# Macaron block on eight cores: weight projections, gate rows and y results moved over other PSUM banks and steps

## The chip, the cores and the metric

One Trainium2 chip, eight cores. Each core runs the same program on one sequence of 512 tokens and reads its own copy of all weights from HBM. No data passes between cores. The metric is the device time in microseconds of the slowest core. Engine names are those of the profile: PE (TensorE matmul), PEld (its weight loads), DVE (VectorE), ACT (ScalarE), POOL (GpSimd), SP (SyncE, which issues nearly all DMAs; ACT can issue some too).

## The reference, cut to what matters

With `x` of shape (8, 512, 128), the block is

```
x = x + 0.5 * ffn(layernorm(x))
x = x + attention(layernorm(x))
x = x + 0.5 * ffn(layernorm(x))

ffn(x):   probs = softmax(x @ gate_w.T + gate_b)            # 8 experts
          gate  = probs where expert is one of the top 2, else 0
          h_e   = relu(x @ w1[e] + b1[e])                   # 128 -> 512
          y_e   = h_e @ w2[e] + b2[e]                       # 512 -> 128
          out   = sum_e gate[:, e] * y_e                    # all 8 experts are computed
```

The attention is a linear one: eight heads of 16, keys and queries expanded to their second-order Taylor features, state and key sum contracted with the queries, quotient, output projection. All is float32 in and out.

## The kernel before, in words

**Arithmetic.** A float32 product is made of three fp32r matmuls: each operand is split in a rounded part (hi) and a rest (lo), and hi*hi, hi*lo and lo*hi are added in PSUM (`three`, L759 to L761, for y; L780, L781, L785 for z). Weights are split once, in the first FFN, and stay in SBUF for the second. ACT makes the hi part (`round_part`, L631), DVE the lo part of w1 (`split_part`, L1239), POOL the lo part of w2 (L503).

**Layout.** Tokens are the columns. Expert blocks are listed in `BLOCKS`: a block is one expert over both halves of the tokens (512 columns) or over one half (256). `ORDER` joins the blocks of the two FFNs; `q` counts blocks, 13 in the first FFN and 13 in the second. Each FFN is cut in 32 units `u` of equal matmul work. In unit `u` PE runs `mm1(u)` (z = w1 * x, into one of three z banks), then whatever `misc` puts at this unit, then `mm2(u - 3)` (y += w2 * h). Between the two, ACT rounds the relu of z (`round_h`, L581) and DVE makes its rest (`split_h`, L1115). Every engine walks the same units in the same order, so a wait in `misc` holds up all matmuls behind it.

**Projection of w1.** The last input row of each w1[e] holds no weight of its own any more: the normalised x is made to carry a constant one there, and the bias is put in that row. So w1[e] is multiplied on PE by a constant matrix first (`project_weights(e)`, L890, two float32 passes over 512 columns), and its result is read from PSUM by ACT and DVE. `PROJECT_UNIT` says at which unit, `projected(e)` in which PSUM bank. Before, that is `y[:, 1]` for e = 1, `Q` for e = 0, 2, 3, 4 and `M` for e = 5, 6, 7. `HI_UNIT` says when ACT rounds part n (part 2e is w1[e], part 2e + 1 is w2[e]), `POOL_LO` when POOL makes its rest. A second user of a bank waits until DVE has read the first (`w_lo`).

**Gates.** Logits on PE, softmax and top 2 in some 20 small DVE operations (`shift_logits`, `first_expert`, `second_expert`, `gate_values`), then `transpose_gates` on PE: plain float32 matmuls with the identity put the unsplit gates at partitions 32 to 39 of `M` (L868), and transposes put their split form at partitions 0 to 15 (L870). ACT copies both to SBUF (`copy_gT`, L615, L617). The unsplit form goes to DRAM and comes back spread over 128 partitions, one row by one DMA, in a ring of three (`gate_rows` of SP, L411, L417). For the blocks in `SELECTED` the DMA would be too late; their row is made by a matmul with a selection matrix (`gate_row`, L903, into `Q`) and an ACT copy (`copy_row`, L623). `gate_y(q)` on DVE (L1137) multiplies y by the gate row; POOL adds (`add_gated`, L511). There are three routes: first FFN, second FFN first half, second FFN second half.

**y banks.** `Y_BANK` gives blocks 0 to 2 banks 0, 1, 2 and from then on banks 0 and 1 in turn; bank 2 is `N`, which the attention uses too.

**Start.** SP issues x's first half, the bias, part 0 (w1[0]), x's second half, small inputs, then the other parts. PE runs a few matmuls on a constant (`keep_busy`, L1067), transposes the bias (L829), projects w1[0], transposes the two halves of the normalised x (L838). DVE takes the statistics of both halves (L1143), then normalises both (L1168).

## Time and profile before

| | us |
|---|---|
| median of three runs | 163.81 (163.61 to 164.62) |
| the profiled execution, its own time | 163.91 |
| its span on the slowest core (core 4) | 162.2 |
| spans of the other cores | 157.3 to 159.1 |
| PE busy on core 4 | 144.9 (89%) |
| DVE / ACT / POOL busy on core 4 | 99.2 / 70.6 / 47.9 |
| chain of work that ended last, share by engine | PE 72%, DVE 15%, ACT 4%, issue 3%, DMA 3% |

The execution's time is 1.7 us more than the longest span. The page of a profile gives busy times by engine, the span in 40 slices, the chain of waits followed back from the last instruction, and the costliest groups of instructions. Rows of other views are listed further down. A row of the order of time reads: start, duration, engine, line, operation, output <- inputs, shape, count of merged instructions, and in brackets how long the engine was idle before it and who ended that wait.

### The profile page before, as it was taken

How to read it: one execution, taken by the hardware profiler on the slowest of the kernel's cores; microseconds unless marked ns; L12 is line 12 of the kernel's file. 1: busy time of each engine (PE TensorE's matmuls, PEld its weight loads, DVE VectorE, ACT ScalarE, POOL GpSimd, SP SyncE). 2: the span in 40 equal slices, each digit the busy share in tenths (PEclk: the TensorE clock that was granted, in tenths of full speed). 3: DMA queues.
4: the chain of work that ended last, by engine and by line, in shares of the span. 5: the costliest groups of instructions: out<-in, count | busy, mean ns of one | idle time of the engine just before them, and what ended most of it. 6: DMA issues, size and time to landing. Idle time of an engine off the chain costs nothing.

```text
span 162.2 us, 2895 instructions; the slowest of 8 cores (157.3 to 162.2 us)
## 1 busy us (share of the span) xinstructions
PE 144.9 (89%) x1053; PEld 121.1 (75%) x1053; DVE 99.2 (61%) x252; ACT 70.6 (44%) x143; POOL 47.9 (30%) x73
## 2 busy tenths in 40 slices
PE   7649978499999999979896999999896899999993
PEld 7448764367787899979884679768895698878992
DVE  1494784313658677695478473896779447566452
ACT  3035743535766457433572426334342444444410
POOL 3263633003173576531673001000311011131130
PEclk9996999957999999999999999999999999999999
DMA  1699860132011012101000000001000123200201
GB/s 50 155 270 268 231 211 0 40 83 74 0 34 32 4 32 67 43 32 27 0 0 4 0 4 0 6 1 58 8 4 0 19 68 110 69 27 5 32 0 65
DMA packets 10131, 8.65 MB, mean 53 GB/s; under 512 B 1462, under 2 KB 8318, under 8 KB 10118
## 3 DMA queue, kind: packets, MB, share of 16 engines
q1 hardware_dynamic: 10034, 8.45, 19.5%
q8 instruction: 8, 0.13, 0.3%
q14 instruction: 5, 0.04, 0.1%
q10 hardware_dynamic: 84, 0.03, 0.1%
HBM read 8.16 MB, written 0.29 MB: 52 GB/s over the span
## 4 chain that ended last, share of the span: by engine, by line
PE 72%; DVE 15%; ACT 4%; issue 3%; DMA 3%; SPq 1%; POOL 0%; DVEq 0%; ACTq 0%
PE y L759 7%; PE y L760 7%; PE y L761 7%; PE z L780 6%; PE z L785 6%; PE z L781 6%; DVE hl L1115 3%; DMA x<-in_x 3%; PE DEN L785 2%; PE DEN L780 2%; PE DEN L781 2%; ACT hh L581 2%; PE z L759 2%; DVE xn L1168 2%; PE M L890 2%
## 5 line engine op out<-in xcount | busy, mean ns | idle before, releaser
L1115 DVE SCALAR_TENSOR_TENSOR hl<-z,hh 128x512 fp32r<-128x512 f32 x46 | 31.6, 689 | 28.7 <-ACT hh L581 28.3
L581 ACT ACTIVATE hh<-z 128x512 fp32r<-128x512 f32 x46 | 27.4, 597 | 37.2 <-PE z L785 37.1
L759 PE MATMUL y<-hh,w2h 128*128 128x256 f32 (+1 forms) x100 | 32.7, 327 | 0.0
L511 POOL TENSOR_TENSOR acc<-acc,gy 128x256 f32<-128x256 f32 (+1 forms) x18 | 16.7, 927 | 48.1 <-DVE gy L1137 48.1
L760 PE MATMUL y<-hl,w2h 128*128 128x256 f32 (+1 forms) x100 | 30.2, 302 | 0.0
L761 PE MATMUL y<-hh,w2l 128*128 128x256 f32 (+1 forms) x100 | 30.1, 301 | 0.0
L780 PE MATMUL z<-xTh,w1h 128*128 128x256 f32 (+1 forms) x76 | 23.2, 322 | 0.0
L781 PE MATMUL z<-xTh,w1l 128*128 128x256 f32 (+1 forms) x76 | 22.5, 313 | 0.0
L759 PEld LDWEIGHTS y<-hh,w2h 128*128 128x128 f32 x100 | 18.8, 188 | 2.0 <-issue 0.9
L760 PEld LDWEIGHTS y<-hl,w2h 128*128 128x128 f32 x100 | 18.9, 189 | 1.7 <-issue 0.9
L761 PEld LDWEIGHTS y<-hh,w2l 128*128 128x128 f32 x100 | 18.8, 188 | 0.9
L1115 DVE SCALAR_TENSOR_TENSOR hl<-DEN,hh 128x512 fp32r<-128x512 f32 x18 | 12.4, 690 | 10.6 <-ACT hh L581 10.4
L785 PE MATMUL z<-xTl,w1h 128*128 128x256 f32 (+1 forms) x76 | 18.8, 313 | 0.0
L503 POOL TENSOR_TENSOR w2l<-stage,w2h 128x512 fp32r<-128x512 f32 x8 | 10.3, 1283 | 22.4 <-ACT w2h L631 22.4
L581 ACT ACTIVATE hh<-DEN 128x512 fp32r<-128x512 f32 x18 | 10.8, 598 | 13.6 <-PE DEN L785 13.4
L780 PEld LDWEIGHTS z<-xTh,w1h 128*128 128x128 f32 x76 | 15.0, 197 | 1.4 <-issue 0.6
L781 PEld LDWEIGHTS z<-xTh,w1l 128*128 128x128 f32 x76 | 15.0, 198 | 0.8
L457 POOL TENSOR_TENSOR rstd<-var,mhalf 128x2 f32<-128x2 f32 x6 | 4.2, 705 | 36.0 <-DVE var L1159 31.6
L785 PEld LDWEIGHTS z<-xTl,w1h 128*128 128x128 f32 x76 | 12.8, 198 | 0.8
L1137 DVE SCALAR_TENSOR_TENSOR gy<-y,b2c,gate 128x256 f32<-128x256 f32 (+1 forms) x21 | 11.4, 542 | 3.0 <-PE y L761 2.8
L780 PE MATMUL DEN<-xTh,w1h 128*128 128x256 f32 (+1 forms) x28 | 8.9, 334 | 0.0
L781 PE MATMUL DEN<-xTh,w1l 128*128 128x256 f32 (+1 forms) x28 | 8.5, 320 | 0.0
(212 smaller groups left out, 250.0 us busy)
## 6 DMA issues: line engine op xcount, KB each, us to landing
stage<-in_w SPq DMA_DIRECT2D x16, 256.0 KB, 6.9
gate<-gates_dr SPq DMA_DIRECT2D x14, 128.0 KB, 2.9
gate<-gates_dr SPq DMA_DIRECT2D x6, 256.0 KB, 3.2
x<-in_x SPq DMA_DIRECT2D x2, 128.0 KB, 3.6
out<-x SPq DMA_DIRECT2D x2, 128.0 KB, 1.7
phq<-in_wkv SPq DMA_DIRECT2D x1, 128.0 KB, 4.7
phq<-in_wq SPq DMA_DIRECT2D x1, 64.0 KB, 5.0
wo<-in_wo SPq DMA_DIRECT2D x1, 64.0 KB, 4.7
```

Source lines behind the costliest of these rows:

```text
L457: pool.tensor_tensor(rstd[:, chunks(o % NH)], var[:, chunks(o % NH)], mhalf[:, :], ALU.pow).then_inc(rstd_ready, 1)
L503: pool.tensor_tensor(part_lo[n][rows], stage[rows, n, :], part_hi[n][rows].bitcast(F32), ALU.subtract).then_inc(w_lo[n], 1)
L511: pool.tensor_tensor(acc[:, tokens(q)], acc[:, tokens(q)], gy[:, q % 2, 0:width(q)], ALU.add).then_inc(acc_done, 1)
L581: act.activation(hh[:, v % RING, :], z_of(v), ACT.Relu).then_inc(h_hi, 1)
L759: pe.matmul(out, a_hi, b_hi, start=start, stop=False)
L760: pe.matmul(out, a_hi, b_lo, start=False, stop=False)
L761: return pe.matmul(out, a_lo, b_hi, start=False, stop=stop)
L780: pe.matmul(out[:, cc * w:(cc + 1) * w], w1h[:, e, col], x_hi, start=(cc == 0), stop=False)
L781: pe.matmul(out[:, cc * w:(cc + 1) * w], w1l[:, e, col], x_hi, start=False, stop=False)
L785: mm = pe.matmul(out[:, cc * w:(cc + 1) * w], w1h[:, e, col], x_lo, start=False, stop=(cc == len(cols) - 1))
L1115: dve.scalar_tensor_tensor(hl[:, v % RING, :], z_of(v), 0.0, hh[:, v % RING, :].bitcast(F32), ALU.max, ALU.subtract).then_inc(h_lo, 1)
L1137: dve.scalar_tensor_tensor(out, y_of(q), b2c[:, e:e + 1], gate[:, q % ROW_RING, 0:width(q)], ALU.add, ALU.mult).then_inc(gy_done, 1)
```

## The change

It does these things:

- **Start.** Part 0 is issued by ACT as its first instruction; SP goes from the bias straight to x's second half. Two more groups of two `keep_busy` matmuls stand after the first projection and after the first transposes.
- **Projections.** `projected(e)` is now Q, y[:, 1], N, Q, M, Q, M, Q for e = 0 to 7, and the projections stand at units 1, 2, 5, 9, 11, 13, 15 (before 1, 2, 4, 6, 9, 12, 15). The rounding on ACT and the rests on POOL follow. e = 4 and e = 5 wait for the copies of the gates and of the gate rows that use the same banks.
- **y banks.** Blocks rotate over three banks in both FFNs. Two waits for the attention's use of `N` are added.
- **Gate rows.** They are made for two blocks at once, at units 8 (first FFN), 4 and 14 (second), before 7, 8 and 4, 5, 13, 13. The two blocks of the first pair have the same expert, so one matmul of 512 columns serves; the others are two matmuls into one bank. One ACT copy of 512 columns into a tile of its own, `row_pair`, follows.
- **Gate transposes.** The split and the unsplit gates lie in one tile of 40 columns with zeros between (`gates_hl`), so that one transpose per 128 tokens gives both. It stands at units 7, 3 and 13 (before 6, 3, 12). ACT copies the split form first, then the unsplit one.

The diff, with unchanged lines left out:

```diff
@@ -86,7 +86,7 @@
...
-Y_BANK = [(0, 1, 2)[q] if q < 3 else (q + 1) % 2 for q in range(len(ORDER))]
+Y_BANK = [(q - FIRST_OF[q >= FIRST_OF[1]]) % 3 for q in range(len(ORDER))]
 def z_bank(v):
@@ -114,24 +114,22 @@
...
-LATE_ROWS = {0: 7, 1: 8, FIRST_OF[FFN2]: 4, FIRST_OF[FFN2] + 4: 13}
-SELECTED = (0, 1, FIRST_OF[FFN2], FIRST_OF[FFN2] + 1, FIRST_OF[FFN2] + 4, FIRST_OF[FFN2] + 5)
+PAIRS = (0, FIRST_OF[FFN2], FIRST_OF[FFN2] + 4)
+PAIR_UNITS = (8, 4, 14)
+LATE_GATES = {2: 12}
+SELECTED = tuple(q + i for q in PAIRS for i in range(2))
...
-def row_unit(q):
-    return LATE_ROWS.get(q, last_unit(q) + LAG - 1)
-def selected_before(q):
-    return sum(p < q for p in SELECTED)
+def pair_of(q):
+    return SELECTED.index(q) // 2
 def gate_unit(q):
-    return max(LATE_ROWS.get(q, 0) + 1, last_unit(q) + LAG + 1)
+    row = PAIR_UNITS[pair_of(q)] + 1 if q in SELECTED else LATE_GATES.get(q, 0)
+    return max(row, last_unit(q) + LAG + 1)
 def route_of(q):
@@ -161,9 +159,9 @@
...
-PROJECT_UNIT = {1: 1, 2: 2, 3: 4, 4: 6, 5: 9, 6: 12, 7: 15}
-HI_UNIT = {1: 1, 2: 2, 3: 3, 4: 3, 5: 4, 6: 5, 7: 6, 8: 7, 9: 9, 10: 10, 11: 12, 12: 13, 13: 14, 14: 16, 15: 17}
-POOL_LO = {1: 1, 3: 3, 5: 5, 7: 7, 9: 9, 11: 12, 13: 14, 15: 17}
+PROJECT_UNIT = {1: 1, 2: 2, 3: 5, 4: 9, 5: 11, 6: 13, 7: 15}
+HI_UNIT = {1: 1, 2: 2, 3: 4, 4: 3, 5: 7, 6: 6, 7: 9, 8: 10, 9: 11, 10: 12, 11: 13, 12: 14, 13: 15, 14: 16, 15: 17}
+POOL_LO = {1: 1, 3: 4, 5: 7, 7: 9, 9: 12, 11: 14, 13: 16, 15: 18}
 def need(eng, sem, count):
@@ -228,12 +226,12 @@
...
-        lg, lg2, ex, first, second, gates = (
-            sb(n, [P, TC, E]) for n in ("lg", "lg2", "ex", "first", "second", "gates"))
+        lg, lg2, ex, first, second = (sb(n, [P, TC, E]) for n in ("lg", "lg2", "ex", "first", "second"))
...
-        gates_hl = sb("gates_hl", [P, TC, 2, E], F32R)
+        gates_hl = sb("gates_hl", [P, TC, QUAD + E], F32R)
...
+        row_pair = sb("row_pair", [P, 2, TH])
@@ -312,6 +310,7 @@
...
+        gates_padded = sem("gates_padded")
@@ -361,7 +360,7 @@
...
         def projected(e):
-            return y[:, 1, :] if e == 1 else Q_bank if e < 5 else M[:, :]
+            return (Q_bank, y[:, 1, :], N[:, :], Q_bank, M[:, :], Q_bank, M[:, :], Q_bank)[e]
         def source_of(n):
@@ -397,6 +396,7 @@
...
             def load_part(n):
+                assert n > 0
@@ -424,7 +424,6 @@
...
-            load_part(0)
@@ -483,6 +482,7 @@
...
+            pool.memset(gates_hl[:, :, 2 * E:QUAD].bitcast(F32), 0.0).then_inc(gates_padded, 1)
@@ -612,15 +612,16 @@
...
+                act.activation(gTs[:, c.start * P:c.stop * P], M[0:2 * E, 0:(c.stop - c.start) * P], ACT.Copy).then_inc(gT_ready, 1)
...
-                act.activation(gTs[:, c.start * P:c.stop * P], M[0:2 * E, 0:(c.stop - c.start) * P], ACT.Copy).then_inc(gT_ready, 1)
-            def copy_row(q):
-                act.wait_ge(row_full, selected_before(q) + 1)
-                need(act, gy_done, q - ROW_RING + 1)
-                act.activation(gate[:, q % ROW_RING, 0:width(q)], Q_bank[:, 0:width(q)], ACT.Copy).then_inc(row_ready, 1)
+            def copy_rows(i):
+                act.wait_ge(row_full, i + 1)
+                if i > 0:
+                    act.wait_ge(gy_done, PAIRS[i - 1] + 2)
+                act.activation(row_pair[:, :, :].rearrange("p a t -> p (a t)"), Q_bank, ACT.Copy).then_inc(row_ready, 1)
             def round_part(n):
@@ -695,13 +696,13 @@
...
-                    for q in range(len(ORDER)):
-                        if ffn_of(q) == f and row_unit(q) == u and q in SELECTED:
-                            copy_row(q)
+                    for i, q in enumerate(PAIRS):
+                        if ffn_of(q) == f and PAIR_UNITS[i] == u:
+                            copy_rows(i)
...
-                        if u == 6:
+                        if u == 7:
@@ -723,9 +724,10 @@
...
-                        if u == 12:
+                        if u == 13:
...
+            act.dma_start(stage[:, 0, :], w1_d[0, :, :]).then_inc(w_loaded[0], 16)
@@ -793,8 +795,10 @@
...
-                    if q == 1:
-                        pe.wait_ge(w_lo[2], 1)
+                    if q in (1, 2):
+                        pe.wait_ge(w_lo[2 * q], 1)
+                    if q == FIRST_OF[FFN2] + 2:
+                        pe.wait_ge(on_ready, 2)
@@ -810,7 +814,7 @@
...
-                    pe.wait_ge(gT_ready, len(ROUTES))
+                    pe.wait_ge(gT_plain, len(ROUTES))
@@ -864,11 +868,10 @@
             def transpose_gates(r):
...
+                if r == 0:
+                    pe.wait_ge(gates_padded, 1)
...
-                    pe.matmul(M[QUAD:QUAD + E, (c - c0) * P:(c - c0 + 1) * P], gates[:, c, :], ident[:, :], start=True, stop=True)
-                for c in range(c0, c1):
-                    mm = pe.transpose(M[0:2 * E, (c - c0) * P:(c - c0 + 1) * P],
-                                      gates_hl[:, c, :, :].rearrange("p n e -> p (n e)").bitcast(F32), ident[:, :])
+                    mm = pe.transpose(M[0:QUAD + E, (c - c0) * P:(c - c0 + 1) * P], gates_hl[:, c, :].bitcast(F32), ident[:, :])
...
             def project_weights(e):
@@ -881,35 +884,42 @@
...
+                    pe.wait_ge(xT_lo, LN1 + 2)
+                elif e == 3:
...
+                elif e == 4:
+                    pe.wait_ge(gT_plain, 1)
...
-                    pe.wait_ge(gT_ready, 1)
-                elif e != 1:
-                    pe.wait_ge(w_lo[2 * (e - 1)], 1)
+                    pe.wait_ge(row_ready, 1)
+                elif e > 5:
+                    pe.wait_ge(w_lo[2 * (e - 2)], 1)
...
-            def gate_row(q):
-                if q == 0:
-                    pe.wait_ge(w_lo[8], 1)
+            def gate_rows(i):
+                q = PAIRS[i]
...
-                if q == 0:
+                if i == 0:
+                    pe.wait_ge(w_lo[6], 1)
...
-                if q == FIRST_OF[FFN2]:
-                    pe.wait_ge(den_floored, TC)
-                need(pe, row_ready, selected_before(q))
-                pe.matmul(Q_bank[:, 0:width(q)], pick[:, ORDER[q][1], :], gTs[:, tokens(q)],
-                          start=True, stop=True).then_inc(row_full, 1)
+                    pe.matmul(Q_bank, pick[:, ORDER[q][1], :], gTs[:, :], start=True, stop=True).then_inc(row_full, 1)
+                else:
+                    if i == 1:
+                        pe.wait_ge(den_floored, TC)
+                    else:
+                        pe.wait_ge(row_ready, i)
+                    for n in range(2):
+                        mm = pe.matmul(Q[:, n, :], pick[:, ORDER[q + n][1], :], gTs[:, tokens(q)], start=(n == 0), stop=(n == 1))
+                    mm.then_inc(row_full, 1)
             def centre_weights():
...
-                pe.wait_ge(w_lo[2 * (E - 1)], 1)
-                pe.wait_ge(gT_ready, 1)
+                pe.wait_ge(w_lo[2 * (E - 2)], 1)
...
             def keys_values(g):
@@ -918,7 +928,7 @@
...
-                    pe.wait_ge(row_ready, selected_before(FIRST_OF[FFN2]))
+                    pe.wait_ge(w_lo[2 * (E - 1)], 1)
@@ -1024,13 +1034,13 @@
...
-                for q in range(len(ORDER)):
-                    if ffn_of(q) == f and row_unit(q) == u and q in SELECTED:
-                        gate_row(q)
+                for i, q in enumerate(PAIRS):
+                    if ffn_of(q) == f and PAIR_UNITS[i] == u:
+                        gate_rows(i)
...
-                    if u == 6:
+                    if u == 7:
@@ -1050,13 +1060,13 @@
...
-                        pe.wait_ge(gT_ready, 2)
+                        pe.wait_ge(gT_plain, 2)
...
-                    if u == 12:
+                    if u == 13:
@@ -1072,7 +1082,9 @@
...
+            keep_busy(2)
...
+            keep_busy(2)
@@ -1083,6 +1095,7 @@
...
+            pe.wait_ge(gy_done, FIRST_OF[FFN2])
@@ -1121,9 +1134,11 @@
...
-                    dve.wait_ge(row_ready, selected_before(q) + 1)
+                    dve.wait_ge(row_ready, pair_of(q) + 1)
+                    row = row_pair[:, SELECTED.index(q) % 2, :]
...
+                    row = gate[:, q % ROW_RING, 0:width(q)]
@@ -1134,7 +1149,7 @@
...
-                dve.scalar_tensor_tensor(out, y_of(q), b2c[:, e:e + 1], gate[:, q % ROW_RING, 0:width(q)],
+                dve.scalar_tensor_tensor(out, y_of(q), b2c[:, e:e + 1], row,
...
             def statistics(o):
@@ -1225,12 +1240,13 @@
...
-                dve.tensor_tensor(gates[:, c, :], ex[:, c, :], first[:, c, :], ALU.mult).then_inc(route_step, 1)
+                need(dve, gT_full, r)
+                plain = gates_hl[:, c, QUAD:QUAD + E].bitcast(F32)
+                dve.tensor_tensor(plain, ex[:, c, :], first[:, c, :], ALU.mult).then_inc(route_step, 1)
...
-                need(dve, gT_full, r)
-                dve.tensor_copy(gates_hl[:, c, 0, :], gates[:, c, :]).then_inc(gates_rounded, 1)
+                dve.tensor_copy(gates_hl[:, c, 0:E], plain).then_inc(gates_rounded, 1)
...
-                dve.tensor_tensor(gates_hl[:, c, 1, :], gates[:, c, :], gates_hl[:, c, 0, :].bitcast(F32),
+                dve.tensor_tensor(gates_hl[:, c, E:2 * E], plain, gates_hl[:, c, 0:E].bitcast(F32),
...
             def split_part(n):
```

## Rows read from the trace of the kernel before

**Rows 1.** Span and mean granted clock of two cores
```profile
core 4: 162.2 us, clock 0.966
core 5: 157.4 us, clock 1.000
```

**Rows 2.** Busy us by stretch, core 5 (engines, clock, DMA share, GB/s)
```profile
39.00:65.00 26.00, 26.00 (x183) 23.28 (x182) 17.91 (x32) 15.11 (x28) 15.90 (x17) 1.00 0.14 37
118.50:126.00 7.50, 5.38 (x41) 4.47 (x40) 4.05 (x12) 2.83 (x7) 0.72 (x1) 1.00 0.08 26
126.00:150.00 24.00, 24.00 (x137) 20.79 (x136) 14.87 (x23) 10.49 (x18) 4.80 (x5) 1.00 0.19 48
```

**Rows 3.** The same by stretch, core 4
```profile
12.00:14.50 2.50, 2.50 (x14) 2.50 (x14) 0.86 (x5) 1.05 (x2) 0.00 (x0) 0.50 0.92 270
32.60:38.70 6.10, 6.10 (x15) 4.26 (x15) 1.57 (x3) 2.08 (x5) 1.28 (x1) 0.50 0.30 71
```

**Rows 4.** Waits of PE, core 5 (us in total, times, longest)
```profile
PE Q L903 <- DVE w1l L1239: 2.2, 1, 2.2
...
PE Q L890 <- DVE w1l L1239: 1.7, 2, 1.1
...
PE M L868 <- DVE gates_hl L1233: 1.4, 1, 1.4
...
PE Q L903 <- ACT gate L623: 0.7, 1, 0.7
```

**Rows 5.** The start in order of time, core 5
```profile
1.71 0.42 SPq L402 DMA_DIRECT2D stage<-in_w  x1
2.16 1.28 ACT L592 ACT_TABLE_LOAD   x1 [2.16 <-POOL b_col L485]
2.17 0.43 SPq L428 DMA_DIRECT2D x<-in_x  x1
...
6.42 0.49 DVE L1143 BATCH_NORM_STATS2 stats<-x 128x6 f32<-128x128 f32 x2 [2.17 <-DMA x<-in_x]
...
8.26 2.16 DVE L1168 TENSOR_SCALAR xn<-x,mv,rstd 128x127 f32<-128x127 f32 x2 [0.17 <-POOL rstd L457]
...
11.34 0.37 PE L780 MATMUL z<-xTh,w1h 128*128 128x256 f32 x1
```

**Rows 6.** The same on core 2
```profile
4.99 0.49 DVE L1143 BATCH_NORM_STATS2 stats<-x 128x6 f32<-128x128 f32 x2 [1.10 <-DMA x<-in_x]
...
9.90 0.36 PE L780 MATMUL z<-xTh,w1h 128*128 128x256 f32 x1
```

**Rows 7.** PE in the first FFN in order of time, core 5
```profile
25.03 1.04 PE L868 MATMUL M<-ident,gates 128*8 128x128 f32 x8
26.00 0.60 PE L870 MATMUL M<-ident,gates_hl 128*16 128x128 f32 x4
26.36 0.36 PE L759 MATMUL y<-hh,w2h 128*128 128x256 f32 x1
...
27.15 0.39 PE L780 MATMUL z<-xTh,w1h 128*128 128x512 f32 x1
```

**Rows 8.** DVE in the same stretch, core 5
```profile
22.05 0.19 DVE L1233 TENSOR_TENSOR gates_hl<-gates,gates_hl 128x32 fp32r<-128x32 f32 x1
```

**Rows 9.** PE, SP and DVE at the third route, second FFN, core 5
```profile
120.42 0.60 PE L868 MATMUL M<-ident,gates 128*8 128x128 f32 x4 [1.38 <-DVE gates_hl L1233]
...
122.69 0.38 PE L903 MATMUL Q<-gTs,pick 16*128 16x256 f32 x1
...
124.09 0.39 PE L759 MATMUL y<-hh,w2h 128*128 128x256 f32 x1
...
121.78 0.29 SPq L411 DMA_DIRECT2D gates_dr<-gTp  x1
...
129.74 0.48 DVE L1137 SCALAR_TENSOR_TENSOR gy<-y,b2c,gate 128x256 f32<-128x256 f32 x1
```

**Rows 10.** DMA issues of gate rows (count, KB each, us to landing)
```profile
gate<-gates_dr SPq DMA_DIRECT2D x14, 128.0 KB, 2.9
```

## The prediction

> **What bounds the kernel now.** I read the spans of all cores first. The slowest core, 4, takes 162.2 us at a mean clock of 0.966; core 5 takes 157.4 at full clock [rows 1]. The busy time by stretch says why: core 4 ran at half clock, 1.2 GHz instead of 2.4, from 12.0 to 14.5 us and from 32.6 to 38.7 [rows 3]. Both stretches are full of matmuls, so they cost half their length, 1.25 + 3.05 = 4.3 us of the 4.8 between the cores. The second begins just after PE has stood still in front of L903, a wait of 2.2 us, here read on core 5 [rows 4].
>
> So I look at the undisturbed core 5 for the order of work, and add the clock afterwards. On it PE is busy for 26.00 of 26.00 us from 39 to 65 and 24.00 of 24.00 from 126 to 150, but only 5.38 of 7.50 from 118.5 [rows 2]. The kernel is bound by PE, except where PE waits in its own order. The list of PE's waits names these places: L903 (first gate row) and L890 (projections) for a DVE split of w1 out of the same bank, L868 (gate transposes) for DVE's gate values, L903 again for ACT's copy of the row before [rows 4]. That is 2.2 + 1.7 + 1.4 + 0.7 = 6.0 us. The start is a chain and not PE work: x's second half lands at 6.42, the first z matmul begins at 11.34 [rows 5].
>
> **The change, part by part, on core 5.**
>
> *Start.* The second half of x is issued 0.46 us earlier (2.17 against 1.71) since part 0 leaves SP's queue [rows 5]. From its statistics to the first z matmul it takes 4.92 us on core 5 and 4.91 on core 2, where the half landed at 4.99 [rows 5, 6]: whatever x gains, the first matmul gains. The gain lies between 0.46 (issue only, if the engines still move part 0 first) and 1.9 (core 2's landing less 0.46: 4.53 against 6.42). Part 0 now starts at ACT's first instruction, while SP issues x's first half, so it is under way earlier and x shares the engines with it rather than stands behind it. I take 1.3, nearer to core 2, which shows that x can come 1.4 us earlier even with part 0 ahead. On ACT nothing is behind the DMA before the table load at 2.16, which waits for POOL anyway [rows 5]; if its issue took longer than that, the bias chain slips, which is not on this path. The first half of x may land later by up to its share; its statistics have 2 us of room. The extra `keep_busy` matmuls lie in waits for x and cost nothing.
>
> Here a rule stands against me. In the Trainium skill, "DMA: Bandwidth & Descriptors", section "Issuing engines are not separate DMA queues", DMAs from different engines run on the same 16 engines and interleave, and a second issuer saves only the issuing time. By that the gain would be the lower bound. Core 2's row shows landing times apart from issue times, so I keep the middle and count the bound as a rival.
>
> *Projections and first gate row.* Putting e = 2 in N and moving e = 3 from unit 4 to 5, e = 4 from 6 to 9 removes the waits of L890, 1.7, and the pair at unit 8 that of L903, 2.2 [rows 4]. What is late next? I followed the units with these durations: a unit of PE is two passes of 0.79 (mm2 from 26.36 to 27.15) or less, DVE needs 0.6 to 0.7 per split and all routing is done at 22.05 + 0.19 [rows 7, 8]. Unit 7 then begins at about 22.6 on PE, its transposes at 23.3, when the gates have been ready for 1 us; the rows' matmul at 25.2 finds the copy done at 24.5, since ACT now makes the split copy first; e = 4 at 27.1 finds the second copy done at 25.1. Each has 0.7 us of room or more, so 3.9 goes, with a lower bound of half of it, 2.0, if DVE with one less pause cannot keep up. The weights' own rest parts on POOL come at most two units later than now and are needed four units after the round.
>
> *Gate transposes.* Without L868 PE saves 25.03 to 26.00 = 0.97 in the first route [rows 7] and half of that in each of the others (two tiles instead of four): 0.97 + 0.5 + 0.5 = 2.0. The wider transpose moves the same 128 rows; I take the cost of L870, and bounds of 0 and 0.97 lost again.
>
> *Gate rows.* In the third route the two rows take PE 122.69 to 124.09 = 1.40, of which 0.7 is the wait for ACT [rows 4, 9]. As a pair without a wait they take about 0.5, two matmuls of 0.2 and a gap: 0.9 saved. The other two pairs save one gap and one small matmul each, 0.3: together 1.5. ACT copies 512 columns at once, hidden beside PE's unit.
>
> *Third route one unit later.* PE stood 1.38 us before L868 at 120.42 [rows 9]; one unit of about 1.4 later the gates are ready as PE comes. 1.4 saved, at least 1.0 if DVE slips. The cover is thin elsewhere: the unsplit gates are written to DRAM only after the split copy, at the same absolute time as now, 121.78, while PE is 3 us ahead. The first loaded row landed 1.4 + 2.9 us later [rows 9, 10], at 126.1; DVE wants it at 129.74 less about 3, 126.7 [rows 9]. If it comes late, DVE waits, and PE has three units of slack before it notices. Zero, up to 0.5.
>
> *y banks.* Three instead of two let the pair be gated later; no wait on a y bank is among PE's waits, so they give 0. Two added waits (attention, second FFN) are on things long done.
>
> **Sum.** 1.3 + 3.9 + 2.0 + 1.5 + 1.4 = 10.1 us. Core 5 goes from 157.4 to 147.3, and with the 1.7 around the span (163.91 less 162.2) to 149.0. The slowest core now pays 4.3 for half clock. The wait that preceded the long stretch goes, and the fillers shorten the idle time ahead of the short one, but not all of it; I leave one short stretch, 1.25: 150.2. That is against the profiled 163.91; the median, 163.81, is 0.1 lower, so 150.1.
>
> **Rivals.** (a) *x no earlier*: 0.46 instead of 1.3 gives 151.0. For it: the landing at 6.42 on core 5, right behind part 0, and the rule above. (b) *The clock still falls for long on one core*: 4.3 instead of 1.25, 153.2. For it: core 4's stretches; against: the pause that went ahead of the longer one goes. (c) *DVE takes the place of the bank waits*: 2.0 of the 3.9 remain, and the third route's stall stays at 1.0, 153.1. For it: between 16 and 22 us DVE has routing and splits without pause. (d) *The stalls only move*, the change doing nothing it says but the smaller instruction count: the PE wait for DVE then appears ahead of the next L890, and 2.0 + 1.5 are saved less the later gates: 160 to 163, or no change if clock falls as well. (e) *Slower*: the clock. With three y banks, three z banks and projections in four banks, PE's stream could break into small pauses after which it stays at 1.2 GHz. Place: first FFN, 12 to 68 us; price: half of each us. Saved are 10.1, so it decides once the slowest core spends over 20 us more at 1.2 GHz than the 8.6 of now; 34 us in all give 149.0 + 17 = 166. Against: PE was fully busy at clock 1.00 for 26 us while it rotated three z banks and two y banks [rows 2]. The Trainium skill, "TensorE: Matmul & The Clock Gate", section "A second HAM failure mode: psum-queue depth-cycling", tells of a kernel whose clock swung between the levels as it cycled through banks.
>
> **Chances.** Forecast 0.55, (a) 0.12, (b) 0.14, (c) 0.11, (d) 0.05, (e) 0.03. The range runs from 148.0 (x as on core 2 and less clock loss: 0.6 and 1.25 off, some 148) to 154.5, (b) and (c) with the lower bound of the start; it leaves out (d), (e) and about a tenth of the rest. Changes below 1% can't be told from none here. Faster by over 1% is all but (e) and half of (d): 0.93; same 0.03; slower 0.04.
>
> **What would show it.** Right: no wait for w1l among PE's waits at L890 and at the row matmul; x's second half landing by 5.5 on most cores; L868's group gone, about 0.4 us of transposes per route; PE busy over 95% from first z matmul to 60 us; granted clock at least 0.98 on every core. Wrong: a new wait of PE for `hl` or `gTp` in units 5 to 9, DVE waiting for the gate-row DMA at the third route, or a half-clock stretch over 3 us.

## The result, and the profile after

The changed kernel takes 150.45 us (median of four executions, 149.77 to 166.6), the kernel before beside it 163.97 (163.61 to 164.62). The ratio is 0.915, 95% interval 0.909 to 0.921: 8.5% faster. In the one execution of 166.6 us the four cores of one die had a granted clock of 0.83 to 0.87; the comparison leaves it out. The forecast was 150.1, range 148.0 to 154.5. So the number held. What stands behind it held for the most part, with one term sized too small, one chain judged off the path, and one term of low clock that stood for something else.

The profiled execution took 150.34 us. First the spans and granted clocks of its cores, to be held against [rows 1]:

```profile
core 0: 148.1 us, clock 1.000
core 1: 146.6 us, clock 0.996
...
core 3: 148.6 us, clock 1.000
...
core 5: 146.7 us, clock 1.000
```

(Cores 2, 4, 6 and 7: 146.4 to 146.7.) No core has a low mean clock any more, and the spans, 157.3 to 162.2 us before, now lie between 146.4 and 148.6. Two cores, 0 and 3, are still 1.4 and 1.9 us longer than core 5.

The page of the slowest core, 3, with the busy time of PE, and the chain that ended last by engine and by line:

```profile
PE 138.9 (93%) x1044; PEld 118.7 (80%) x1044; DVE 98.6 (66%) x252; ACT 70.2 (47%) x140; POOL 48.2 (32%) x74
...
PE 74%; issue 11%; DVE 7%; DMA 3%; ACT 1%; POOL 1%; SPq 0%; DVEq 0%; POOLq 0%
PE y L762 6%; PE y L763 6%; PE y L761 6%; PE z L782 6%; PE z L787 6%; PE z L783 6%; PE N L761 3%; PE N L762 3%; PE N L763 3%; PE Q L897 3%; DMA b1c<-in_b 3%; PE DEN L787 3%; PE DEN L782 3%; PE DEN L783 3%; PE y L1077 2%
```

PE is busy for 138.9 us where it was 144.9, and DVE's share of the chain fell from 15% to 7%. New in the chain is `DMA b1c<-in_b`, the load of the bias; the x load has gone from it.

PE's waits on core 5, the core of the prediction's sum (us in total, times, longest), which answer to [rows 4]:

```profile
PE N L967 <- DVE stage L1279: 1.5, 2, 1.2
...
PE DEN L833 <- DMA b1c<-in_b: 0.7, 1, 0.7
```

All four waits of [rows 4] are gone: neither the projections (L897 now) nor the gate rows (L907, L914) nor the gate transposes (L874) wait for anything. What is left belongs to the attention, which the change does not touch, and to the start. The stretch after the first z matmul is full (busy us of PE, PEld, DVE, ACT and POOL, then clock, DMA share, GB/s; core 5):

```profile
9.90:60.00 50.10, 50.10 (x316) 42.22 (x314) 36.07 (x85) 31.34 (x59) 24.56 (x32) 1.00 0.47 101
```

Then the gates of the first and third route on core 5, in order of time, to be held against [rows 7, 9]:

```profile
20.40 0.19 DVE L1249 TENSOR_TENSOR gates_hl<-gates_hl 128x32 fp32r<-128x32 f32 x1
...
21.98 0.60 PE L874 MATMUL M<-ident,gates_hl 128*40 128x128 f32 x4
...
22.68 0.57 ACT L615 ACTIVATE gTs<-M 16x512 fp32r<-16x512 f32 x1
...
23.92 0.50 PE L907 MATMUL Q<-gTs,pick 16*128 16x512 f32 x1
...
112.44 0.18 DVE L1249 TENSOR_TENSOR gates_hl<-gates_hl 128x16 fp32r<-128x16 f32 x1
...
112.68 0.40 PE L874 MATMUL M<-ident,gates_hl 128*40 128x128 f32 x2
```

In the first route the gates are ready at 20.59, 1.39 before PE comes; the copy is ready at 23.25, 0.67 before the row matmul. In the third the gates are ready at 112.62 and PE comes at 112.68: no wait, and nothing to spare. The four transposes of the first route hold PE for 0.36 us (the next matmul starts at 22.34).

**Where the time went, core 5.** I put the same landmark of both kernels side by side, as the time by which the changed kernel is ahead:

```
landmark on PE                  before    after   ahead   gained in the piece
first z matmul                   11.34     9.90    1.44   1.44  start
centring of wkv, unit 18         49.12    41.85    7.27   5.83  first FFN
first transpose for LN2          94.25    86.96    7.29   0.02  attention
output projection of half 1     106.97    98.90    8.07   0.78  second route
second transpose for LN2        110.98   103.22    7.76  -0.31
logits, third route             112.78   105.01    7.77   0.01
end                             157.4    146.7    10.7    2.93  third route
```

**Where the rest of the slowest core's time lies.** From the first z matmul to the end, all eight cores of the changed kernel take 136.7 or 136.8 us. So nothing behind the first z matmul tells the slowest core from the others; all of it is the start. There the first z matmul comes at 9.60 to 10.02 on six cores, at 11.31 on core 0 and at 11.92 on core 3. Core 3's start, in order of time:

```profile
1.12 2.93 PE L1077 MATMUL y<-filler 128*128 128x128 f32 x12 [1.12 <-DVE filler L1396]
...
5.48 0.21 ACT L592 ACTIVATE b_col<-b1c 128x4 f32<-128x4 f32 x1 [2.04 <-DMA b1c<-in_b]
5.59 0.37 PE L833 MATMUL DEN<-ident,b1c 128*32 128x128 f32 x1 [1.55 <-DMA b1c<-in_b]
5.76 1.06 PE L1077 MATMUL y<-filler 128*128 128x128 f32 x4
...
6.62 1.91 PE L883 MATMUL Q<-ident,b_col 128*128 128x128 f32 x8
...
7.63 1.88 POOL L494 TENSOR_TENSOR pick<-ident 16x1024 fp32r<-16x1024 f32 x1
7.70 2.16 DVE L1183 TENSOR_SCALAR xn<-x,mv,rstd 128x127 f32<-128x127 f32 x2 [0.17 <-POOL rstd L456]
8.32 1.84 PE L897 MATMUL Q<-stage,less_last 128*128 128x512 f32 x2
...
10.21 0.60 ACT L632 ACTIVATE w1h<-Q 128x512 fp32r<-128x512 f32 x1 [3.93 <-PE Q L897]
...
11.92 0.37 PE L782 MATMUL z<-xTh,w1h 128*128 128x256 f32 x1
```

And core 5's:

```profile
4.16 0.49 DVE L1158 BATCH_NORM_STATS2 stats<-x 128x6 f32<-128x128 f32 x2 [3.09 <-DMA x<-in_x]
...
4.67 0.21 ACT L592 ACTIVATE b_col<-b1c 128x4 f32<-128x4 f32 x1 [1.23 <-DMA b1c<-in_b]
4.78 0.27 PE L833 MATMUL DEN<-ident,b1c 128*32 128x128 f32 x1 [0.73 <-DMA b1c<-in_b]
4.89 0.61 PE L1077 MATMUL y<-filler 128*128 128x128 f32 x4
...
5.04 0.48 DVE L1158 BATCH_NORM_STATS2 stats<-x 128x6 f32<-128x128 f32 x2
...
5.34 1.06 PE L883 MATMUL Q<-ident,b_col 128*128 128x128 f32 x8
...
6.23 1.02 PE L897 MATMUL Q<-stage,less_last 128*128 128x512 f32 x2
```

On core 3 the bias lands 0.8 us later and PE stands for 1.55 us. Behind that the same groups take 1.06 for 0.61, 1.91 for 1.06 and 1.84 for 1.02 us, which is what 1.2 GHz instead of 2.4 would give. PE was as slow ahead of the pause: the start fillers (`y<-filler`, one `keep_busy` matmul is two in the profile) take 2.93 us for twelve, on core 5 too, where eight matmuls of the same shape take 1.06 at full speed and 1.91 at half. So PE is slow from its first matmul on every core, and core 3 differs from core 5 in how late it comes up to speed. The granted clock of the view by stretch reads 1.00 for this time on core 3 (5.50 to 9.50), so here the durations tell what the clock column does not. x is not what is late: both pairs of xn are done at 9.86, before w1h is begun. The later landing alone is not it either: on core 7 the bias lands at 4.71 and the first z matmul is at 9.86, on core 0 at 4.86 and 11.31, with the groups behind it at 1.06, 1.91 and 1.85 us as on core 3.

### The profile page after: what moved, and what is told of

Same layout as the page of the kernel before. It is cut to its first block, busy times and chain, and to the rows that moved or that the text cites. A ratio compares the mean times of both kernels' runs of the same rounds, so it can differ in the third digit from the quotient of the medians.

```text
span 148.6 us, 2871 instructions; the slowest of 8 cores (146.4 to 148.6 us)
## 1 busy us (share of the span) xinstructions
PE 138.9 (93%) x1044; PEld 118.7 (80%) x1044; DVE 98.6 (66%) x252; ACT 70.2 (47%) x140; POOL 48.2 (32%) x74
## 4 chain that ended last, share of the span: by engine, by line
PE 74%; issue 11%; DVE 7%; DMA 3%; ACT 1%; POOL 1%; SPq 0%; DVEq 0%; POOLq 0%
PE y L762 6%; PE y L763 6%; PE y L761 6%; PE z L782 6%; PE z L787 6%; PE z L783 6%; PE N L761 3%; PE N L762 3%; PE N L763 3%; PE Q L897 3%; DMA b1c<-in_b 3%; PE DEN L787 3%; PE DEN L782 3%; PE DEN L783 3%; PE y L1077 2%
## 5 line engine op out<-in xcount | busy, mean ns | idle before, releaser
L761 PE MATMUL y<-hh,w2h 128*128 128x256 f32 (+1 forms) x72 | 24.4, 339 | 0.0
L782 PE MATMUL z<-xTh,w1h 128*128 128x256 f32 (+1 forms) x76 | 22.2, 311 | 0.0
L762 PE MATMUL y<-hl,w2h 128*128 128x256 f32 (+1 forms) x72 | 21.9, 305 | 0.0
L763 PE MATMUL y<-hh,w2l 128*128 128x256 f32 (+1 forms) x72 | 21.9, 304 | 0.0
L761 PEld LDWEIGHTS y<-hh,w2h 128*128 128x128 f32 x72 | 13.6, 188 | 1.8 <-issue 0.7
L762 PEld LDWEIGHTS y<-hl,w2h 128*128 128x128 f32 x72 | 13.6, 189 | 1.7 <-issue 1.1
L763 PEld LDWEIGHTS y<-hh,w2l 128*128 128x128 f32 x72 | 13.5, 188 | 0.7
L761 PE MATMUL N<-hh,w2h 128*128 128x256 f32 (+1 forms) x32 | 10.8, 337 | 0.0
L762 PE MATMUL N<-hl,w2h 128*128 128x256 f32 (+1 forms) x32 | 9.8, 308 | 0.0
L763 PE MATMUL N<-hh,w2l 128*128 128x256 f32 (+1 forms) x32 | 9.8, 307 | 0.0
```

The source lines that it names most:

```text
L761: pe.matmul(out, a_hi, b_hi, start=start, stop=False)
L762: pe.matmul(out, a_hi, b_lo, start=False, stop=False)
L763: return pe.matmul(out, a_lo, b_hi, start=False, stop=stop)
L782: pe.matmul(out[:, cc * w:(cc + 1) * w], w1h[:, e, col], x_hi, start=(cc == 0), stop=False)
```

## The experiments

My theory for the eight cores in common: four waits and some small matmuls of PE went, each at its own price. For the slowest core: its first z matmul is the later of two chains, bias to projected w1[0] and x to xT, and a pause for the bias keeps PE at the low clock. The rivals are given with each kernel. Expectations name cores and terms as in the prediction. The kernel before ran beside each: 164.13 us for the first four, 163.85 for the next four, 164.25 for 9 to 11, 164.57 for 12.

**1. Start as before** (part 0 goes back to SP, the rest of the change stays)

```
 sp: load x half 0; load bias
+    load part 0
     load x half 1
-act: load part 0
```

> The changed kernel with part 0 of the weights issued by SP between the bias and x's second half again; the added matmuls on the constant stay. Theory (on most cores the start is x's chain, on the two slowest cores it is the bias, which lands late beside part 0): the bias lands by 4 us again on every core, x's second half at 6.3 to 6.7 on most, so the first z matmul stands at 11.3 to 11.8 on nearly all cores; the span of the many rises from 146.6 to about 148.1, the slowest is about 148.5, and the time is 150.0 to 150.8, no change against 150.45. Rival (the start's part of the prediction held on the slowest core too): the slowest core loses 1.3 us and the time is about 151.8.

Measured: 152.18 us (150.78 to 152.35), ratio 0.927 (0.920 to 0.934). By the time the rival held (151.8). The profiled execution was the shortest, 150.78, with a longest span of 149.0. Its x's second half on core 2, in order of time:

```profile
7.37 0.49 DVE L1158 BATCH_NORM_STATS2 stats<-x 128x6 f32<-128x128 f32 x2 [2.91 <-DMA x<-in_x]
12.28 0.36 PE L782 MATMUL z<-xTh,w1h 128*128 128x256 f32 x1
```

With part 0 ahead of it, the statistics of x's second half began at 5.2 to 7.4 depending on the core, in the changed kernel at 4.7 to 5.9. The bias came at 3.45 to 3.9 instead of 4.3 to 5.5. So moving part 0 to ACT trades a late x for a less late bias. By the medians it is worth 1.7 us, but this trace shows only 0.4 of it (first z matmul at 12.28 against 11.92). In the three longer executions two to four cores had a mean clock of 0.989 and spans of 149.9 to 150.6. No trace of them was kept, so the other 1.3 us are not explained; low clock has a part in them.

**2. Bias ahead of part 0, both from ACT**

```
 sp: load x half 0
-    load bias
     load x half 1
 act:
+    load bias
     load part 0
```

> The changed kernel with the bias issued by ACT ahead of part 0, and x's second half next after the first on SP. Theory (the slowest cores wait for the bias and then pay with a slow clock in the projection): the bias lands below 4 us on all cores, the first z matmul stands at 9.5 to 10.0 on all, spans 146.0 to 146.8, time 148.2 to 148.6. Rival (x's landing sets the slowest cores): x's second half moves 0.46 us earlier at most, spans of the slowest fall by up to 0.5, time about 150.0. Rival (the two slow cores just get less of HBM, whichever transfer stands first): something else lands late there, time stays at 150.4.

Measured: 149.87 us (149.74 to 150.33), 0.915 (0.911 to 0.920). The bias was in time on every core (3.45 to 4.2), which is the half of the theory that held. But on cores 1 and 7 x's second half came at 6.3 and those two now end last, at 148.0. The time misses the 148.2 to 148.6 of the theory. Core 7:

```profile
6.29 0.49 DVE L1158 BATCH_NORM_STATS2 stats<-x 128x6 f32<-128x128 f32 x2 [2.05 <-DMA x<-in_x]
11.20 0.37 PE L782 MATMUL z<-xTh,w1h 128*128 128x256 f32 x1
```

**3. More start fillers**: `keep_busy(6)` to `keep_busy(11)`, so that PE does not pause ahead of a late bias.

> The changed kernel with 11 instead of 6 matmuls on the constant at the very start, so that PE has no pause while it waits for the bias. Theory (on the slow cores the pause of 1.5 us keeps the clock at 1.2 GHz through the first projection: its two passes take 1.84 us there and 1.02 elsewhere, the eight before them 1.91 us): both take about half, the first z matmul on the slow cores moves from 11.9 to 10.3, and the time falls to about 149.0. Rival (the landing of the bias alone sets it): nothing falls, 150.4, or up to 0.5 more where the fillers end after the bias has landed.

Measured: 149.68 us (149.38 to 152.05), 0.914 (0.909 to 0.919); spans 146.5 to 147.6. On core 3 the bias lands at 5.09, again later than on any other core, but the groups behind it run at full speed, as they do on all eight cores. The first z matmul is at 10.34:

```profile
5.09 0.21 ACT L592 ACTIVATE b_col<-b1c 128x4 f32<-128x4 f32 x1 [1.65 <-DMA b1c<-in_b]
...
6.48 1.06 PE L883 MATMUL Q<-ident,b_col 128*128 128x128 f32 x8
...
7.38 1.02 PE L897 MATMUL Q<-stage,less_last 128*128 128x512 f32 x2
```

With no pause and more matmuls ahead of it the doubled durations are gone. The run changes both at once. The starts of all profiled cores, 112 in fourteen kernels, tell more. The two projection passes were slow (1.28 to 1.92 us instead of 1.02 to 1.17) on 16 of the 24 cores with the longest waits for the bias (0.70 us and more), and on none of the 88 others. But a long wait does not always do it. Core 6 of experiment 7 waited as long as core 3 of the changed kernel and was at full speed at once:

```profile
5.59 0.27 PE L833 MATMUL DEN<-ident,b1c 128*32 128x128 f32 x1 [1.55 <-DMA b1c<-in_b]
...
6.15 1.06 PE L883 MATMUL Q<-ident,b_col 128*128 128x128 f32 x8
7.04 1.02 PE L897 MATMUL Q<-stage,less_last 128*128 128x512 f32 x2
```

So the wait for the bias makes a late rise of the clock likely; what decides it on a given core stays open. The fillers also stand ahead of the bias matmul where the bias is early, so less is won than the slowest core had lost: the first z matmul is at 9.7 to 10.9 on the eight cores, where six of the changed kernel had 9.6 to 10.0.

**4. The two added fillers of the change taken out**: without the `keep_busy(2)` behind the projection and behind the first transposes.

> The changed kernel without the two groups of matmuls on the constant that it added. Theory (they keep TensorE's clock up through the wait for x): at least one core falls to 1.2 GHz for 2 to 3 us near the first units, and the time rises by 0.5 to 1.3 to 151.0 to 151.7. Rival (the clock holds without them, since x comes earlier and the long pause at the first gate row is gone): 150.2 to 150.6, no change.

Measured: 150.82 us (150.09 to 150.95), 0.919 (0.912 to 0.927), which can't be told from the changed kernel. All clocks 0.998 or more, no slow stretch in the first FFN. The longest span (core 7, 149.2) was again a late bias (6.11). So with the new order of loads they are not what holds the clock. Whether they help where x is late is open: experiment 1 has them with the old order of loads, and no low clock in its trace. Nor are they free where the projection is late. From the copy w1h on ACT to the first z matmul it takes 1.7 us on cores 0 and 3 of the changed kernel (10.21 to 11.92 on core 3) and 1.4 on cores 0 and 4 here (9.98 to 11.36 on core 0), since eight matmuls less stand ahead of the last transposes. These 0.3 us are inside the spread that the bias gives the median.

**5. The new start alone, in the kernel before**

```
 sp: load x half 0; load bias
-    load part 0
     load x half 1
+act: load part 0
+    keep_busy(2)  (twice, as in the change)
```

> The kernel before with the new start alone: part 0 issued by ACT, two groups of two matmuls on the constant added. Theory (the start gives 1.4 to 1.7 us to the first z matmul on most cores, nothing to those where the bias lands late, and PE still pauses 2.2 us at the first gate row): spans of the undisturbed cores 155.7 to 156.2, one or two of eight still fall to 1.2 GHz near 30 to 38 us, time 161.5 to 163.5. Rival (the start's fillers are what keeps the clock up): no core under clock 0.99, slowest span below 158, time below 160.0.

Measured: 161.87 us (160.51 to 162.09), 0.987 (0.981 to 0.992). The start alone gives 2.0 us, and PE's waits in the first FFN stay (core 0: L903 2.2, L890 1.5). No core has the short stretch of low clock any more, which three cores of the kernel before had between 10 and 16 us. Behind the pause that ends at the gate row the clock still falls, on four cores where I had expected one or two, here on core 0 (columns as in [rows 2]):

```profile
28.00:36.00 8.00, 7.53 (x23) 5.14 (x24) 2.67 (x5) 3.52 (x8) 1.28 (x1) 0.79 0.76 94
```

The slowest core, 6, at 160.3, had this stretch and a late bias: a wait of 1.7 us, projection passes of 1.91 us and a first z matmul at 12.80.

**6. The projections alone, in the kernel before** (banks, units, and the steps of ACT and POOL that follow them)

```
-PROJECT_UNIT = {1: 1, 2: 2, 3: 4, 4: 6, 5: 9, 6: 12, 7: 15}
+PROJECT_UNIT = {1: 1, 2: 2, 3: 5, 4: 9, 5: 11, 6: 13, 7: 15}
...
-            return y[:, 1, :] if e == 1 else Q_bank if e < 5 else M[:, :]
+            return (Q_bank, y[:, 1, :], N[:, :], Q_bank, M[:, :], Q_bank, M[:, :], Q_bank)[e]
```

> The kernel before with only the projections' banks and units, and the rounding and rests that follow them, as changed; single gate rows, two y banks and both sets of gate transposes stay. Theory (PE stood 3.9 us for banks, and the pause ahead of the first gate row is what precedes the long stretch at 1.2 GHz): PE's waits at L890 and L903 for w1l vanish, an undisturbed core falls from 157.4 to 153.0 to 153.5, no core has the stretch near 32 to 38 us, slowest span 154.5 to 155.0 for the short one at the start, time 156.2 to 156.8. Rival (DVE takes the place of the bank waits): undisturbed cores stay above 155 with a new wait for DVE. Rival (the clock's fall has nothing to do with the pause): a core still has a stretch of 6 us at 1.2 GHz, slowest span above 156.5, time above 158.

Measured: 158.36 us (156.89 to 158.63), 0.966 (0.961 to 0.971). The waits for w1l are gone from PE's list; the two of the third route stay (core 0):

```profile
PE M L868 <- DVE gates_hl L1237: 1.4, 1, 1.4
...
PE Q L907 <- ACT gate L623: 0.7, 1, 0.7
```

No core has a low clock between 20 and 60 us, where core 4 of before had 6 us of it [rows 3]. That is the half of the theory that held. The time misses its 156.2 to 156.8, since the start is the old one and all eight cores have the short slow stretch, where three of the kernel before had it. Core 2, where x came as late as 7.79:

```profile
12.00:16.00 4.00, 4.00 (x20) 4.00 (x21) 1.79 (x7) 1.26 (x3) 0.00 (x0) 0.50 0.95 266
...
20.00:60.00 40.00, 40.00 (x236) 32.53 (x236) 27.83 (x63) 25.64 (x50) 19.05 (x17) 1.00 0.21 60
```

Experiments 5 and 6 thus tell the two half-clock stretches of [rows 3] apart: the long one went with the waits for the banks (none of eight cores, against two before and four in experiment 5), the short one with the new start.

**7. The third route one unit earlier**: transposes at unit 12, the row pair at 13 (the pair still as one).

> The changed kernel with the third route's transposes at unit 12 and its pair of rows at unit 13 again. Theory (the gates come one unit too late for unit 12): PE waits 1.4 us there for DVE's gate values, every span is 1.2 to 1.4 us longer, time 151.6 to 151.9. Rival (what freed this stretch was the pair and the third y bank): no wait above 0.3, 150.4 to 150.7.

Measured: 151.71 us (151.28 to 152.26), 0.928 (0.924 to 0.932), 1.3 us more than the changed kernel. PE on core 5 again waits as in [rows 9]:

```profile
PE M L874 <- DVE gates_hl L1249: 1.4, 1, 1.4
```

The move of one unit is worth the 1.4 that the prediction gave it.

**8. The selection matrix later**: POOL builds `pick` only after both pairs of xn, by a wait ahead of it.

> The changed kernel with POOL's selection matrix made only once DVE has normalised both halves of x. Theory (the second pair of xn operations takes 2.16 us instead of 0.58 because that POOL operation, 1.88 us, runs at the same time): both pairs take 0.58, x's chain is 1.5 us shorter; then the projection's chain decides, and the first z matmul moves from 9.6 to 10.0 to 8.8 to 9.3 on most cores, not at all on cores with a late bias; spans of most 145.9, slowest 148.0, time 149.8 to 150.4. Rival (the xn pair is slow for another reason, such as what it writes): it stays at 2.16 us, and nothing moves.

Measured: 150.41 us (150.13 to 151.96), 0.922 (0.917 to 0.927). On core 3 the four xn operations and `pick` no longer overlap:

```profile
5.77 1.31 DVE L1184 TENSOR_SCALAR xn<-x,mv,rstd 128x127 f32<-128x127 f32 x4
...
7.16 1.89 POOL L495 TENSOR_TENSOR pick<-ident 16x1024 fp32r<-16x1024 f32 x1 [0.72 <-DVE xn L1184]
```

Four take 1.31 us where core 5 of the changed kernel took 2.86 (6.12 to 8.98), and five cores reach the first z matmul at 8.7 to 9.9. Three cores (1, 2, 7) did not, at 11.1 to 12.0: the groups behind their bias were slow. Its landing alone does not set this, as core 2 had it at 4.63 and core 5, with 9.05, at 4.71. So the x chain can be cut by over a microsecond without any gain for the kernel, since the slowest core is set by the other chain.

**9 and 10. Both chains cut.** Kernel 9 joins 2, 8 and eight fillers. Kernel 10 differs from it in the loads: ACT issues the bias alone, and SP part 0 behind both halves of x. The edit of kernel 10:

```
 sp: load x half 0
-    load bias
     load x half 1
+    load part 0
-act: load part 0
+act: load bias
 pe:
-    keep_busy(6)
+    keep_busy(8)
 pool, ahead of pick:
+    wait for both pairs of xn
```

> The changed kernel with the three cures together: ScalarE issues the bias and then part 0, SyncE the two halves of x with nothing between them; POOL builds pick only after both xn pairs; eight start fillers instead of six. Theory (the slowest core's start is the later of two chains, bias to projected weights and x to xT, and each cure shortens one): bias at 3.5 to 4.2, xn pairs of 0.6 us, projection passes at 1.06 and 1.02 us, first z matmul at 8.8 to 9.3 us on all cores and at the latest 10 where x lands late; slowest span 145.5 to 147.0, time 147.5 to 149.0, ratio to before about 0.905. Rival (whatever is issued, some core's landing is late and PE falls to 1.2 GHz there): one or two cores with the first z matmul at 11 or later, slowest span 148 or more, time 149.7 to 150.3, no better than the changed kernel.

> As e9_all_start_fixes, but part 0 goes back to SyncE, behind both halves of x; ScalarE issues the bias alone. Theory: x comes earliest of all variants, part 0 is needed only by the projection after the bias-column matmuls (at about 7 us), so x chain and bias chain both fit and the first z matmul is at 8.7 to 9.3 us on all cores: time 147.5 to 148.8. Rival: part 0, issued third on SyncE at about 1.7 us, lands after 7 us on some core, PE waits for it and the first z matmul is at 10 to 11 there: 149 to 150.

Measured: kernel 9 took 149.46 us (148.66 to 152.89), 0.913 (0.907 to 0.919), kernel 10 148.88 (148.61 to 149.23), 0.911 (0.906 to 0.916). All six executions of kernel 10 lie below the lowest of the changed kernel, 149.77, by 0.5 to 1.2 us; the two did not run in one comparison, and the intervals of their ratios overlap. By the medians it is 1% faster. Its spans, 146.4 to 147.5, are the narrowest of all. But the first z matmul is at 9.3 to 10.7, not at the 8.7 to 9.3 of the theory. Core 1, where bias and x were there early, shows what is late next:

```profile
6.19 1.02 PE L898 MATMUL Q<-stage,less_last 128*128 128x512 f32 x2
6.49 2.25 SPq L402 DMA_DIRECT2D stage<-in_w  x1
6.62 2.06 ACTq L598 DMA_DIRECT2D w1l<-b1r  x1
...
8.73 0.60 ACT L633 ACTIVATE w1h<-Q 128x512 fp32r<-128x512 f32 x1 [3.41 <-issue]
```

The projection ends at 7.21, but ACT, which must copy it, is held at 6.62 to 8.68 in issuing the DMA that places the bias rows. On core 2 it is part 0, which lands at 7.8, as the rival said (1.81 us of waiting, first z matmul at 10.71). On cores 3, 5, 6 and 7, with 9.7 to 10.1, it is mainly neither: there the eight fillers end only at 4.9, and the eight matmuls behind the bias take 1.28 to 1.66 us, part of them still at the low speed. A kernel with that DMA behind the copy was not tried.

Kernel 9 also shows what a faster start can run into. In its profiled execution, the 152.89 us, core 1 had the first z matmul at 8.73 and then waited for w1[2]. Behind that wait PE ran at half clock for six to seven us (the second row is the stretch, columns as in [rows 2]), and the span was 151.1:

```profile
14.12 1.97 PE L898 MATMUL N<-stage,less_last 128*128 128x512 f32 x2 [2.18 <-DMA stage<-in_w]
...
14.00:21.00 7.00, 6.88 (x24) 5.70 (x25) 3.83 (x11) 1.84 (x4) 2.01 (x10) 0.51 0.85 217
```

The wait is as long as the 2.2 us ahead of the long stretch of the kernel before. It is one core of one execution; waits for the same load of 0.5 us (core 4 of kernel 10) and 1.3 us (core 5 of experiment 8) left the clock at 1.00.

**11. Gate transposes twice**

```
-                for c in range(c0, c1):
+                for c in [*range(c0, c1), *range(c0, c1)]:
```

> The changed kernel with each route's gate transposes issued twice into the same tile (12 matmuls more in all), so that their price in place can be read. Theory (each transpose costs PE its own time on the path, as the term of 2.0 us for the removed group of the kernel before supposes): the group takes 1.0 to 1.2 us in the first route instead of 0.60 and 0.8 in the others instead of 0.40, slowest core and time 1.0 to 1.5 us up: 151.3 to 152.2. Rival (what follows waits for the ACT copies or the gate rows anyway, so the transposes are covered): less than 0.4 us up, 149.9 to 150.9.

Measured: 151.20 us (151.04 to 151.45), 0.925 (0.919 to 0.931), 0.75 more than the changed kernel. From first z matmul to the end it is 137.5 to 138.0 on the eight cores instead of 136.7 or 136.8: 0.9 us for eight matmuls more (four, two and two; the expectation's twelve was a miscount), 0.11 each. In the first route on core 0 the group of eight took

```profile
21.64 1.04 PE L874 MATMUL M<-ident,gates_hl 128*40 128x128 f32 x8
```

So they lie on PE's path at full price, against the rival, at a price below my 1.0 to 1.5 in all.

**12. The y banks as before**

```
-Y_BANK = [(q - FIRST_OF[q >= FIRST_OF[1]]) % 3 for q in range(len(ORDER))]
+Y_BANK = [(0, 1, 2)[q] if q < 3 else (q + 1) % 2 for q in range(len(ORDER))]
```

> The changed kernel with the old rotation of the y banks (three at first, then two), all else kept; projections, rows and transposes stay where the change puts them. The prediction costed the third y bank at nothing, since PE never waited on a y bank before. Theory: still nothing, PE's list of waits shows no wait for gy, time as the changed kernel, 149.8 to 150.9. Rival (first FFN gained 0.66 us more than the steps summed to; gating the first pair later, after unit 9, makes the two old banks run out, so the third bank is what lets the later row pairs go by without a wait): PE waits for gy of DVE in the first and second FFN, 0.5 to 2 us in all, time 151.0 to 152.5.

Measured: 150.50 us (149.59 to 150.94), 0.918 (0.910 to 0.927). From the first z matmul to the end it is 136.8 to 137.0 us, against 136.7 or 136.8, and PE's list has no wait for a y bank. The third bank is worth about 0.1 us; the rival fell.

## Why the prediction was right, and where it was not

*Start, 1.3.* On core 5 the statistics of x's second half began at 5.04 instead of 6.42, 1.38 earlier, and the first z matmul came 1.44 earlier. Rival (a), 0.46, fell: with part 0 no longer ahead on the same queue the landing moves by more than the issue. The first half paid for it: its statistics began at 4.16 instead of 3.28 on core 5, and the second half was there by the time DVE was done with the first. So the 2 us of room that the prediction gave the first half are used up on six of eight cores, and an earlier second half would give them nothing. The Trainium skill, "DMA: Bandwidth & Descriptors", section "Issuing engines are not separate DMA queues", says that transfers from different issuers interleave on the same engines, and that a second issuer saves only the time of issuing. The second part differs from the measurement, which decides: 1.38 against 0.46 us of issuing. With the first part the trace agrees, in another place than I had put it: part 0 now runs beside the bias, and that one pays, at 4.3 to 5.5 instead of 3.45 to 3.9 (experiment 1).

*The step that failed* is the remark on the bias in that part: that "the bias chain slips, which is not on this path". On cores 0 and 3 it is the path. It makes the first z matmul 1.4 and 2.0 us later than on core 5. The added matmuls, of which the prediction says that they "lie in waits for x and cost nothing", lie on this path too and cost some 0.3 us of it (experiment 4). On core 3 the copy w1h begins 2.74 later than on core 5 (10.21 against 7.47). Of this 0.8 is the later landing and 2.1 the low clock in the groups behind it (1.06 + 1.91 + 1.84 less 0.61 + 1.06 + 1.02). Of the 2.74, 2.0 are seen at the first z matmul, as core 5 waits for xn at that point. My sum left "one short stretch, 1.25" of low clock on the slowest core, thought of as the short one of [rows 3], which lay at 12.0 to 14.5 us. The surplus that I reckoned from it (150.2 less 149.0 = 1.2) and the measured one (148.6 less 146.7 = 1.9) are near each other, but the cause is another: a late bias, and PE coming up to speed late behind it. That the forecast fits the median so well is in part luck: core 5 came out 0.6 lower than forecast and the slowest core's surplus 0.7 higher.

*Projections and first row, 3.9: too small.* First FFN in all gained 5.83 us; the sum had 3.9 + 0.97 + 0.3 = 5.17. PE's idle time in this piece fell by just 3.89 (33.89 busy of 37.78 before, 31.95 of 31.95 after), so the waits were sized right. The busy time fell by 1.94, against the 1.27 of the transposes and rows. Experiment 6 says on which side the other 0.7 lies. There PE has no pause from first z to the centring of wkv on core 0 and takes 33.97 us, of which 3.88 run at a mean clock of 0.79 and so some 0.8 too long: 33.2. That is 4.6 less than before, for the projections alone; and 1.2 remain for transposes and rows, as forecast. These are estimates. Some 0.2 of the 0.7 can be read off. Where a wait stood ahead, the two passes of a projection took 1.13 and 1.12 us (core 5, before), where six of the seven behind the first z matmul take 1.02 after, and one 1.10:

```profile
19.45 1.13 PE L890 MATMUL Q<-stage,less_last 128*128 128x512 f32 x2 [1.06 <-DVE w1l L1239]
...
23.97 1.12 PE L890 MATMUL Q<-stage,less_last 128*128 128x512 f32 x2 [0.61 <-DVE w1l L1239]
```

So here a wait cost PE its idle time and 0.1 us more. What the other 0.5 are stays open.

*What is late next.* Nothing, as worked out: gates 1.4 us ahead of the transposes (forecast 1), the copy 0.67 ahead of the rows (forecast 0.7). Rival (c) fell with it.

*Gate transposes, 2.0, and rows, 1.5.* The second route gained 0.78, for 0.5 + 0.3. By experiment 11 a wide transpose costs 0.11 us; the four take 0.36 (21.98 to 22.34), as the four narrow ones of the kernel before did (26.00 to 26.36 [rows 7]), so the wider tile costs nothing here. 

*Third route.* 2.93 us for the 1.4 + 0.5 + 0.9 = 2.8. Experiment 7 shows 1.3 of it by itself. DVE never waits for a gate row by DMA there; the thin cover held. 

*What went back.* 0.31 us between output projection and second LN2 transpose: PE comes 0.3 earlier and waits for xn that much longer (0.89 us instead of 0.56). The prediction didn't have this term.

*y banks, 0,* held (experiment 12). *Fillers, 0,* held on the cores where x decides; where the bias does, they cost 0.3 us. That they shorten a clock stretch was not seen.

*The clock.* Rival (b) fell, as did (e): every core keeps 1.00 through the 50 us after the first z matmul, though PE goes round three z banks, three y banks and four projection banks. The effect that the Trainium skill tells of in "TensorE: Matmul & The Clock Gate", section "A second HAM failure mode: psum-queue depth-cycling", is not to be seen in this trace. Experiments 5 and 6 show where the clock was lost before: the long stretch went with the waits for Q, the short one with the new start. The change thus wins 10.7 us on an undisturbed core, and 13.6 on the slowest (162.2 to 148.6).

## What to carry to other kernels

Look at which instruction a wait holds up and what shares its buffer: four PSUM banks instead of three for short-lived results, and later units, gave 3.4% with the same work (experiment 6), and a step moved by one unit 1.3 us more (experiment 7). Where every core does the same, take the time from a landmark to the end on each: if it is equal, as here (136.7 us), all that sets the slowest core lies ahead of the landmark, and there every input that feeds the first matmul has to be on time on every core, not only the largest one. Cutting one of two chains that meet gives little or nothing until the other is cut too (experiments 2, 8 and 10). A kernel that starts faster also reaches its next loads sooner, and can wait for them (kernel 9).

## What the runs showed of the hardware

- TensorE ran at half speed by the durations (1.84 us for 1.02, 1.91 for 1.06) in a stretch for which the granted clock reads 1.00. In the eleven kernels with six start fillers it starts at that speed on every core (2.93 us for the twelve passes of the fillers). It was still slow in the projection passes only on cores that had waited 0.70 us or more for the bias, 16 of 24, and on no core with eleven fillers and no wait (experiment 3). A wait of 1.55 us was followed by full speed once (experiment 7).
- The same load lands at different times on cores that issue it at the same time: the statistics of x's second half begin at 4.1 to 6.8 us within kernel 9, the bias lands at 4.3 to 5.5 in the changed kernel. A small load early in one queue is not safe from a big one of another: the bias came at 3.45 to 3.9 while part 0 stood behind it in SP's queue (experiment 1).
- Two xn operations take 0.60 us alone and 2.16 while POOL builds `pick` (1.88 us; 7.63 to 9.51). They end at 9.86, about one operation after POOL does. The Trainium skill, "SBUF — State Buffer", section "Who interferes with whom", has VectorE and GpSimd share one pair of ports by an exclusive lock, held for a whole instruction; the trace agrees, and so does experiment 8, where they don't overlap and four take 1.31 us.
- Issuing the second of the two bias rows' DMAs from ACT took 0.76 or 0.82 us on seven cores of kernel 10 and 2.06 on core 1, while SP was at its own issue of 2.25. ACT ran no other instruction in that time.
